# A four-layer graph network: reordering layer 2's products, merging two hop products, and moving work between engines

### What is the reference?

```python
# layer 0: attention; q, k, v are h times a weight plus a bias
weight = adj * exp(q @ k.T); weight /= sum(weight, axis=2); out = weight @ v
# layer 1: transition from two columns of h @ Wv, then three hops
e = leaky_relu(sj[None, :] + si[:, None] + ab); t = adj * exp(e); t /= sum(t, -1) + 1e-12
out = relu(h @ W0 + b0 + (t @ h) @ W1 + b1 + (t @ t @ h) @ W2 + b2)
# layer 2: attention over masked scores
Wh = h @ W; e = leaky_relu(Wh @ a[:256] + (Wh @ a[256:]).T)
att = softmax(where(adj > 0.5, e, -9e15), axis=1); out = elu(att @ Wh)
# layer 3: one softmax weight per node
s = (h @ Wq.T) @ (h @ Wk.T).T / 8; w = softmax(sum(s * adj, -1), axis=nodes); out = w * (h @ Wv.T)
```

### What does the change do?

Layer 2 no longer transposes and splits h. GpSimd makes hc = max(x - mean, 0), that is h without its 1/std, which is positive and is put back as a factor of the attention weights and of the scores. The scores are VectorE dots of hc with W times a, whose rows are made once at the start. Then hc is mixed by att (float32), the result is split, and W follows as a split product. Layer 1's W1 and W0 are one 512-column product. Four means are no longer negated, three constants are folded into other operations, and two scalings go from VectorE to GpSimd. The pipeline has nine stages, each engine's list has a new order, and the PSUM banks are dealt out anew.

```diff
-STAGES = 7
+STAGES = 9
+FULL_FROM = 7
...
-        hop1 = psum[:, 0].rearrange("p (j d) -> p j d", j=G)
-        hop0 = psum[:, 3].rearrange("p (j d) -> p j d", j=G)
-        turn2 = psum[:, 5].rearrange("p (c n) -> p c n", c=C)
-        wh = psum[:, 1:3]
-        mix2 = psum[:, 2].rearrange("p (j d) -> p j d", j=G)
+        hop10 = psum[:, 0:2]
+        mixh = psum[:, 2].rearrange("p (c n) -> p c n", c=C)
+        v2 = psum[:, 3].rearrange("p (j d) -> p j d", j=G)
...  TensorE
-                        last = pe.transpose(turn2[:, c, N * 0:N * 1], normed2[:, s, 0, P * c:P * (c + 1)], ident[:, :])
-                        last = pe.transpose(turn2[:, c, N * 1:N * 2], normed2[:, s, 1, P * c:P * (c + 1)], ident[:, :])
-                        last = accumulate(pe, wh[:, j, 0:D + 2], [(h_hi2[:, s, :, N * j:N * (j + 1)], w) for w in w_wh], start=True)
-                        last = accumulate(pe, wh[:, j, 0:D + 2], [(h_lo2[:, s, :, N * j:N * (j + 1)], w_wh[0])], stop=True)
-                        last = pe.matmul(mix2[:, j, :], att2[:, s, j], wh_sb[:, s, j, 0:D], start=True, stop=True)
+                            last = pe.matmul(mixh[:, c, N * j:N * (j + 1)], hc[:, s, j, P * c:P * (c + 1)], att2[:, s, j], start=True, stop=True)
+                        last = accumulate(pe, v2[:, j, :], [(mixh_hi[:, s, :, N * j:N * (j + 1)], w) for w in w_wh], start=(j == 0))
+                        last = accumulate(pe, v2[:, j, :], [(mixh_lo[:, s, :, N * j:N * (j + 1)], w_wh[0])], stop=(j == G - 1))
-                        last = accumulate(pe, hop0[:, j, :], [(h_hi1[:, s, :, N * j:N * (j + 1)], w) for w in w_hop0], start=(j == 0))
-                        last = accumulate(pe, hop1[:, j, :], [(h_hi1[:, s, :, N * j:N * (j + 1)], w) for w in w_hop1], start=(j == 0))
+                        last = accumulate(pe, hop10[:, j, :], [(h_hi1[:, s, :, N * j:N * (j + 1)], w) for w in w_hop10], start=True)
+                        accumulate(pe, hop10[:, j, :], [(h_lo1[:, s, :, N * j:N * (j + 1)], w_hop10[0])])
...  VectorE
-                    vec.tensor_scalar(negmean2[:, s], moments2[:, s, :, 0], -1.0, None, ALU.mult)
-                    last = vec.tensor_tensor(att2[:, s], exp2[:, s], suminv2[:, s].unsqueeze(2).broadcast_to([P, G, N]), ALU.mult)
-                    last = vec.tensor_tensor(trans[:, s], alpha[:, s], rowinv1[:, s].unsqueeze(2).broadcast_to([P, G, N]), ALU.mult)
-                    last = vec.tensor_scalar(rowsum1e[:, s], rowsum1[:, s], ROWSUM_EPS, None, ALU.add)
-                    last = vec.tensor_scalar(kbias[:, s], val0_sb[:, s, :, 0], vectors[:, 2:3], None, ALU.add)
-                    last = vec.tensor_scalar(si[:, s], hop2_cols[:, s, :, 0], sij_const[:, 0:1], None, ALU.add)
-                    last = vec.scalar_tensor_tensor(h_lo2[:, s], turn2, 0.0, h_hi2[:, s].bitcast(F32), ALU.max, ALU.subtract)
+                    last = vec.tensor_tensor(mixh_lo[:, s], mixh, mixh_hi[:, s].bitcast(F32), ALU.subtract)
+                    for j in range(G):
+                        for v in range(2):
+                            last = vec.tensor_tensor_reduce(dot_terms[:, s, j, v], hc[:, s, j], attention_rows[:, v], rstd2[:, s, j:j + 1], 0.0,
+                                                            ALU.mult, ALU.add, accum_out=cols2[:, s, j, v:v + 1])
...  GpSimd
-                    last = pool.tensor_scalar(normed2[:, s, 1], x2[:, s, 1], negmean2[:, s, 1:2], rstd2[:, s, 1:2],
-                                              ALU.add, ALU.mult)
+                        last = pool.tensor_scalar(hc[:, s, j], x2[:, s, j], moments2[:, s, j, 0:1], 0.0, ALU.subtract, ALU.max)
+                        last = pool.tensor_scalar(att2[:, s, j], exp2[:, s, j], suminv2[:, s, j:j + 1], rstd2[:, s, j:j + 1], ALU.mult, ALU.mult)
+                        last = pool.tensor_scalar(trans[:, s, j], alpha[:, s, j], rowinv1[:, s, j:j + 1], None, ALU.mult)
...  ScalarE
+                    last = act.activation(kbias[:, s], val0[:, :, 0], ACT.Identity, bias=vectors[:, 2:3])
+                    last = act.activation(mixh_hi[:, s], mixh, ACT.Copy)
```

More of the change, by code:

```diff
@@ L211, in graph_layers_kernel @@
         s_load_adjT0 = [sem(f"load_adjT0_{i}") for i in range(2)]
+        s_load_adj1 = [sem(f"load_adj1_{i}") for i in range(2)]
+        s_load_adjT2 = [sem(f"load_adjT2_{i}") for i in range(2)]
         s_stat0 = sem("stat0")
@@ L232, in graph_layers_kernel @@
         s_rowinv0 = sem("rowinv0")
+        s_xb = sem("xb")
         s_x1 = sem("x1")
-        s_load_adj1 = [sem(f"load_adj1_{i}") for i in range(2)]
         s_stat1 = sem("stat1")
@@ new lines, in step @@
+                if live(5):
+                    p, s = pair(t, at - 5)
+                    count = held(pool, p + 1)
+                    pool.wait_ge(s_constants, 4)
+                    pool.wait_ge(s_aggr2, count)
+                    for j in range(G):
+                        last = pool.tensor_scalar(hc[:, s, j], x2[:, s, j], moments2[:, s, j, 0:1], 0.0, ALU.subtract, ALU.max)
+                if live(5):
+                    p, s = pair(t, at - 5)
+                    pool.wait_ge(s_mom2, p + 1)
+                    last = pool.tensor_tensor(rstd2[:, s], vareps2[:, s], minus_half[:, :], ALU.pow)
+                    last.then_inc(s_rstd2, 1)
@@ new lines, in step @@
+                if live(1):
+                    p, s = pair(t, at - 1)
+                    if first(p):
+                        pool.wait_ge(s_value_bias, G)
+                    if exists(p - 2):
+                        pool.wait_ge(s_x1, p - 1)
+                    last = pool.tensor_tensor(xb[:, s], x0[:, s], value_bias[:, :, :], ALU.add)
+                    last.then_inc(s_xb, 1)
+                if live(4):
+                    p, s = pair(t, at - 4)
+                    count = held(pool, p + 1)
+                    pool.wait_ge(s_constants, 4)
+                    pool.wait_ge(s_rowinv1, count)
+                    for j in range(G):
+                        last = pool.tensor_scalar(trans[:, s, j], alpha[:, s, j], rowinv1[:, s, j:j + 1], None, ALU.mult)
+                    last.then_inc(s_trans, 1)
@@ new lines, in step @@
+                if live(5):
+                    p, s = pair(t, at - 5)
+                    act.wait_ge(s_hop1_t, p + 1)
+                    last = act.activation(hop1_upper[:, s], hop10[:, :, 0:D], ACT.Copy)
+                    last.then_inc(s_hop1_up, 1)
+                if live(2):
+                    p, s = pair(t, at - 2)
+                    if first(p):
+                        act.wait_ge(s_vectors, 1)
+                    act.wait_ge(s_keyq_lo, p + 1)
+                    for m in range(C):
+                        last = act.activation(keyq_sb[:, s, m, :], keyq[:, m, :], ACT.Identity, bias=vectors[:, m:m + 1])
+                    last.then_inc(s_keyq_out, 1)
@@ new lines, in step @@
+                if live(4):
+                    p, s = pair(t, at - 4)
+                    if first(p):
+                        split_upper1()
+                    act.wait_ge(s_turn1_1, p + 1)
+                    last = act.activation(h_hi1[:, s], turn1, ACT.Relu)
+                    last.then_inc(s_hi1, 1)
+                if live(6):
+                    p, s = pair(t, at - 6)
+                    act.wait_ge(s_max2, p + 1)
+                    for j in range(G):
+                        last = act.activation(exp2[:, s, j], leaky2[:, s, j], ACT.Exp, bias=negmax2[:, s, j:j + 1],
+                                              accum_out=sum2[:, s, j:j + 1])
+                    last.then_inc(s_exp2, 1)
@@ new lines, in step @@
+                if live(4):
+                    p, s = pair(t, at - 4)
+                    act.wait_ge(s_sjrow, p + 1)
+                    for j in range(G):
+                        last = act.activation(z1[:, s, j], sjrow[:, N * j:N * (j + 1)], ACT.Identity, bias=hop2_cols[:, s, j, 0:1])
+                    last.then_inc(s_z1, 1)
+                if live(2):
+                    p, s = pair(t, at - 2)
+                    act.wait_ge(s_val0_lo, p + 1)
+                    last = act.activation(kbias[:, s], val0[:, :, 0], ACT.Identity, bias=vectors[:, 2:3])
+                    last.then_inc(s_kbias, 1)
@@ L688, in step @@
                 if live(6):
                     p, s = pair(t, at - 6)
+                    pe.wait_ge(s_dots2, p + 1)
+                    for j in range(G):
+                        last = pe.transpose(wh1row[:, N * j:N * (j + 1)], cols2[:, s, j, 0:1].broadcast_to([N, P]), ident[:, :])
+                    last.then_inc(s_wh1row, 1)
+                if live(5):
+                    p, s = pair(t, at - 5)
+                    pe.wait_ge(s_trans, p + 1)
+                    pe.wait_ge(s_exp0, upto(p + 3))
+                    for j in range(G):
+                        last = pe.transpose(transT[:, N * j:N * (j + 1)], trans[:, s, j], ident[:, :])
+                    last.then_inc(s_transT, 1)
@@ new lines, in step @@
+                if live(5):
```

(164 more changed lines are left out.)

984 lines of the change are left out of this document (368 added, 616 removed).

### Where does the old version spend its time?

One profiled execution on the slowest core, in us unless ns is written; L12 is line 12 of the kernel. 1 busy time (PEld: TensorE's weight loads), 2 busy tenths in 40 slices (PEclk: granted clock), 3 DMA queues, 4 the chain that ended last, 5 costly groups with the idle time before them and its releaser, 6 DMA issues.

```text
span 636.2 us, 14189 instructions
## 1 busy us (share of the span) xinstructions
PE 608.4 (96%) x4584; PEld 584.9 (92%) x4584; DVE 535.7 (84%) x2065; ACT 334.9 (53%) x869; POOL 305.4 (48%) x424
## 2 busy tenths in 40 slices
PE   6799999999999999999999999999999999999863
PEld 6689999999999999999999999999999999999853
DVE  1678988989888889988888999888889898889862
ACT  1455655555556555555565555555555555555421
POOL 1354544455655445466454455654544556533311
PEclk9999999999999999999999999999999999999976
DMA  7112012111111111111111111101111111001100
GB/s 232 34 35 69 16 43 59 59 52 42 48 38 58 58 58 58 50 41 38 45 58 58 58 58 41 50 25 58 58 58 58 58 33 51 32 34 35 37 31 33
DMA packets 24727, 32.61 MB, mean 51 GB/s; under 512 B 2806, under 2 KB 15484, under 8 KB 24700
## 3 DMA queue, kind: packets, MB, share of 16 engines
q1 hardware_dynamic: 24700, 32.27, 15.9%
HBM read 23.87 MB, written 8.39 MB: 51 GB/s over the span
## 4 chain that ended last, share of the span: by engine, by line
PE 92%; DVE 3%; ACT 2%; POOL 1%; DMA 1%; issue 1%; POOLq 0%; DVEq 0%
PE psum L84 54%; PE psum L682 7%; PE psum L859 5%; PE psum L764 4%; PE psum L819 4%; PE psum L891 2%; PE psum L772 1%; PE psum L786 1%; PE psum L780 1%; PE psum L749 1%; PE psum L698 1%; PE psum L835 1%; PE psum L899 1%; PE psum L743 1%; PE psum L905 1%; PE psum L868 1%
## 5 line engine op out<-in xcount | busy, mean ns | idle before, releaser
L84 PE MATMUL psum<-w_hi,h_hi 128*128 128x258 f32 (+2 forms) x768 | 219.7, 313 | 1.9 <-ACT h_hi L552 1.8
L84 PE MATMUL psum<-w_lo,h_hi 128*128 128x258 f32 (+2 forms) x768 | 205.3, 294 | 0.0
L84 PEld LDWEIGHTS psum<-w_hi,h_hi 128*128 128x128 f32 x768 | 146.3, 191 | 3.5 <-issue 2.2
L84 PEld LDWEIGHTS psum<-w_lo,h_hi 128*128 128x128 f32 x768 | 146.7, 191 | 0.8
L84 PE MATMUL psum<-w_hi,h_lo 128*128 128x258 f32 (+2 forms) x768 | 136.0, 300 | 0.0
L84 PEld LDWEIGHTS psum<-w_hi,h_lo 128*128 128x128 f32 x768 | 109.4, 191 | 0.0
L435 POOL TENSOR_TENSOR rstd<-vareps,minus_half 128x2 f32<-128x2 f32 x32 | 22.1, 690 | 163.8 <-DVE vareps L1117 163.8
L456 POOL TENSOR_TENSOR rstd<-vareps,minus_half 128x2 f32<-128x2 f32 x32 | 30.5, 954 | 53.7 <-DVE vareps L1174 53.6
L414 POOL TENSOR_TENSOR rstd<-vareps,minus_half 128x2 f32<-128x2 f32 x32 | 22.6, 706 | 61.0 <-DVE vareps L996 61.0
L587 ACT ACTIVATE z<-psum,si 128x128 f32<-128x128 f32 x64 | 20.0, 363 | 55.7 <-PE psum L835 54.3
L1199 DVE TENSOR_TENSOR hop_rest<-psum,hop_upper 128x512 fp32r<-128x512 f32 x32 | 22.1, 691 | 29.1 <-ACT hop_upper L526 29.1
(11 more groups left out here) (153 smaller groups left out, 1752.0 us busy)
## 6 DMA issues: line engine op xcount, KB each, us to landing
x<-x_in SPq DMA_DIRECT2D x32, 256.0 KB, 2.7
adjT<-adjT_in SPq DMA_DIRECT2D x64, 128.0 KB, 2.1
y_out<-y SPq DMA_DIRECT2D x32, 256.0 KB, 2.0
adj<-adj_in SPq DMA_DIRECT2D x32, 128.0 KB, 2.1
w_all<-weights_in SPq DMA_DIRECT2D x1, 770.0 KB, 7.4
w_all<-weights_in SPq DMA_DIRECT2D x1, 642.0 KB, 7.2
w_setup<-setup_in SPq DMA_DIRECT2D x1, 517.0 KB, 5.7
w_setup<-setup_in SPq DMA_DIRECT2D x1, 514.0 KB, 4.3
```

The source lines that it names most:

```text
L84: last = pe.matmul(out, a, b, start=(start and n == 0), stop=(stop and n == len(steps) - 1))
```

### How long did it take before?

| | before |
|---|---|
| median of three runs | 635.15 us |
| span of the profiled execution | 636.2 us |
| TensorE matmul busy | 608.4 us (96%), 4584 instructions |
| VectorE busy | 535.7 us (84%), 2065 instructions |
| ScalarE busy | 334.9 us (53%) |
| GpSimd busy | 305.4 us (48%) |
| chain that ended last | PE 92%, DVE 3%, ACT 2% |
| VectorE, mean of one: layer 2's attention scaling, layer 1's transition scaling | 400 ns, 394 ns |
| VectorE, mean of one: key bias, layer 1's score constant, its row-sum constant | 372 ns, 220 ns, 150 ns |
| VectorE, layer 1's masked row sum (two of 128x128 in a pair) | 294 ns and 80 ns for the sum's read |
| GpSimd, mean of one normalization of layer 2 (128x256) | 554 and 559 ns |

### What did the forecast say?

TensorE was taken to bound each of 32 pairs, 18.27 us before; about 0.55 us less a pair saves 17 us and a longer fill and drain adds 6: 635 - 17 + 6 = 624 us, range 610 to 640.

### What happened to the run time?

New time over old: 1.159, so slower.

The changed kernel takes 738.04 us (median of four runs, 735.37 to 740.7) against 637.21 us for the kernel before on the same chip: a ratio of 1.159, 95% interval 1.154 to 1.164. It is slower by 101 us. Forecast were 624 us.

The account below looks back on a forecast made before the run.

Parts of the forecast that it names:

- the four negations: On VectorE: four negations at 0.16 us go out, part of 2.9 us a pair removed there.
- a way to the other side: VectorE beside GpSimd slowed or waiting: pair 18.3 or 18.5 us, about 645 us; chance of slower by over 1% 0.18.
- the length of a pair: Steady stretch: TensorE, busy without a gap, sets the time between repeats of the same program piece, 18.27 us.
- 0.55 us shorter: TensorE, per pair: four layer 2 transposes out save 0.44 us, wider products 0.12; 17 us over 32 pairs.
- The 512-column products: On TensorE: twelve at 0.23 us, 2.76, replace twenty-four of 256 columns at 0.12, 2.88, saving 0.12 us.
- The mixing: Layer 2 on TensorE: mixing hc costs the columns that mixing Wh did, so no change.
- Start and end: Filling and draining: nine stages instead of seven add two thin steps, 5 to 8 us.
- VectorE's share: VectorE hardly gets shorter: 2.9 us out, 2.8 in, keeping 16.3 us of a 17.7 us pair, 92%, under TensorE.
- the four dots: New on VectorE: four dots of 128x256 at 0.53 us each, part of 2.8 us a pair added.

### Why was the prediction wrong?

**The main cause: subtract-then-multiply costs GpSimd 1.23 us for 128x256 where add-then-multiply costs 0.55.** The change stopped negating the means on VectorE, which saves 0.16 us an operation there, and let GpSimd subtract the mean instead. With just the three negated means put back, and all else of the change kept, the kernel took 637.18 us instead of 738.04, against 635.54 for the kernel before in the same comparison: the whole loss. With the subtraction alone put into the kernel before, its normalizations went to 1.23 us and more as well, and the kernel only to 652.09 us: there TensorE stayed busy for 199.88 of 200 us. So the loss is the slow form in a kernel whose pair waits for GpSimd; how much of that waiting comes from the new order and how much from GpSimd's other new operations was not separated. GpSimd by itself, beside idle engines, took 0.54 us for add-multiply and 1.21 for subtract-multiply.

By the Trainium skill, "GPSIMD Engine Reference", section "3.1 Elementwise — side-by-side cycle accounting", a body of up to two operations runs at 1.03 cycles an element. The trace comes close for multiply-multiply, (2.15 - 1.73) / 4 / 128 columns = 0.82 ns, near one cycle at the page's 1.2 GHz. Subtract-multiply is also two operations and took more than twice as long for the same columns, so for it the measurement decides.

**Where the prediction failed.** It counted the four negations as 0.64 us of VectorE time taken out and put no price on GpSimd's side, as if the normalization stayed what it was. It named GpSimd only as a way to the other side, with "four more operations a pair" that would at worst make the pair 18.5 us. The six normalizations alone took 7.4 us a pair instead of 3.7 in the kernel before (3.3 with the means put back), and the pair took 21.0 us and more. A change of the operation inside an instruction can be a change of its price; that line of the diff was taken for bookkeeping.

**Why an engine that is 71% busy sets the time.** The prediction took the length of a pair to be TensorE's own, with VectorE next, so that the busiest engine's time sets it. In the changed kernel no engine is full: TensorE is busy for 174 of 200 us, VectorE for 155, GpSimd for 152. The chain goes round: GpSimd works through its list from layer 1's scaling over the normalizations to the attention weights, 12.4 us; TensorE waits for these (51 us for layer 3's rows, 27 for the attention weights over the run); VectorE waits for ScalarE behind TensorE; GpSimd waits 4 us a pair for VectorE's last operation. From the attention weights round to the next scaling it is 8.55 us. Each engine's list is in order, so the parts add up along this loop: 21.0 us. By these numbers, an estimate, 4.1 us less of normalizations (from 7.4 to 3.3) leave 16.9, under TensorE's own 17.95, and with the three means put back TensorE indeed had no gap. Moving the layer-1 scaling back to VectorE took only 19 us off, and the wait reappeared at GpSimd's next operation. Restoring layer 0's negated mean alone, for whose result TensorE had waited 1.7 us in the whole run, took 30 us off, and restoring layer 3's alone 52. So it is the length of the list that counts, more than the one operation that is seen being waited for.

**What the idle gaps cost on top.** After TensorE had stood idle for 1.71 and 1.04 us its granted clock was 0.54 to 0.61 for 4 us, about 1.2 GHz instead of 2.4, and that pair took 22.6 us instead of 21.0. The next pair had the same two gaps and a clock of 1.00, so not every such gap costs this; every third or fourth pair was a long one. In the kernel before the clock was 1.00 throughout the steady stretch.

**The terms of the sum that were sized.** With the negated means put back TensorE is again busy without a gap, so the terms can be read. The pair was put at 0.55 us shorter; it is 0.32 shorter (18.27 to 17.95 us). The 512-column products came out as said, 0.23 us each. The mixing was said to cost what it did: as eight pieces of 128 columns it takes 0.99 to 1.04 us, as four of 256 it took 0.87; and the eight pieces of layer 0's scores went from 0.89 to 0.95, which together is about 0.2 us of what is missing. Start and end were put at 5 to 8 us more; with span less 32 pairs they went from 52 to 60. So 32 x 0.32 = 10 us are saved and 8 given back: even without the subtracting normalizations 624 us was not reached, and the change came out even, 637.18 us against 635.54.

VectorE's share was put too low: 16.3 us of a pair of 17.7, or 92%. With the three negations back it is busy for 195 of 200 us, 17.5 of a pair of 17.95. The negations are 0.47 us of that, and the four dots 2.33 instead of 2.12. Layer 1's masked row sum went from 294 to 679 ns an operation in that run: of the two in a pair one takes 0.28 us and the other 1.38 (from 336.94 us), beside GpSimd's addition of the value bias (336.72 to 338.16). That leaves VectorE next in line.

### What carries over to other kernels?

Price the operation, not only the engine and the shape: two arithmetic operations in the same instruction can differ by a factor of two on GpSimd, so read the duration of the exact form, or measure it alone, before folding a sign or a constant into it. When engines work in-order lists that wait for one another, look for the loop: an engine that is 70% busy can set the period, and its wait may only move when a single operation is taken out. A gap on TensorE may cost more than its length, when the clock falls behind it.

### What did the runs show of the hardware?

GpSimd alone, 128x256 float32, one tensor and per-partition scalars: add-multiply 0.54 us, multiply-multiply 0.54, multiply alone 0.91, subtract-maximum and add-maximum 1.12, subtract-multiply 1.21. One operation less is not cheaper: multiply alone on 128 columns takes 0.58 us, multiply-multiply 0.43. These come from one execution, with four operations of each form.

Beside VectorE operations of 128x512 that read two operands from SBUF, back to back, add-multiply on GpSimd took 2.0 us instead of 0.54. With the three means put back, layer 1's masked row sum on VectorE took 1.38 us instead of 0.28 beside GpSimd's addition of the value bias; both read two operands from SBUF. The Trainium skill, "SBUF — State Buffer", section "Who interferes with whom", says that a VectorE instruction with two SBUF inputs contends with a GpSimd instruction that reads SBUF; these traces agree.
